# Two gated layers with attention and experts: folded query weights, residual in PSUM, choice by thresholds, a second layer in two streams

### What is the reference?

```python
x = x + tanh(g_xattn[0]) * L0_xattn(layernorm(x), ctx, ...)   # q = xWq+bq, k = ctxWk+bk, softmax(qk/sqrt(8)), v, Wo
x = x + tanh(g_ffn[0])   * L0_ffn(layernorm(x), ...)
x = x + tanh(g_xattn[1]) * L1_xattn(ctx, layernorm(x), mask, ...)
x = x + tanh(g_ffn[1])   * L1_ffn(layernorm(x), ...)

# L0_ffn: every one of 8 experts takes the 256 tokens of all 2048 that give it the highest probability
Sm = softmax(xf @ Wr + br); G, idx = top_k(Sm.T, 2048 // 8)
mid = silu(xf[idx] @ W_up[group] + b_up)           # 341 hidden, two experts share an up weight
y = zeros.at[idx].add(G * (mid @ W_down + b_down))

# L1_ffn: 2 shared and 16 routed experts of 64 hidden; every token takes its best 4
shared = gelu(xt @ shared_up) @ shared_down
routed = (gelu(xt @ routed_up) * gate_of_top4) @ routed_down
```

### Which lines change?

- Queries are no longer computed: the query weights (centred) are multiplied into the keys, once, and scores are products of these keys with the normalised rows plus one. The scores for the maxima stay in fp32r; the scores proper are one fp32 product in place of three fp32r products.
- The first attention's residual is added by an identity product in PSUM, from transposed x loaded from memory. Statistics are read from PSUM. Router logits are eight more columns of the same product, scaled by the inverse deviation; the rows of the blocks that are not owned are not normalised a second time.
- Inverse deviations are exp(-0.5 ln(v)) on ScalarE in place of a power on GpSimd.
- The expert choice: own tokens are ranked among themselves for each expert; every 16th rank gives a threshold, counted against the others' tokens; a second round places the cut among the 16 between. Sixteen comparisons of 256 columns and eight counts replace 64 counts.
- Up products of both layers are plain fp32; the hi and lo parts of weights and rows, and their loads, are gone.
- The second layer goes tile by tile in two streams with their own banks; its residuals and the final sum stay in PSUM.
- The pipelines of the first layer's blocks are two deep instead of three; the lists of all engines are new.

```diff
-DEPTH = 3
+DEPTH = 2
...
+TURN1, SCORE1, MAX1, SUM1 = (TP, PQ), (ST0, ST1), (SM0, SM1), (PV, SU)
...
-            def queries(layer, b):
-                s = 128 * layer_tiles(layer)
...
-                fill(PQ)(pe.matmul(bank[PQ][:, 0:s], w(f"wq{layer}"), XT[:, b, 0:s], start=True, stop=True))
+            def keys_by_weights(layer):
+
+                is_read(pe, TP, "WQ", layer)
+                if layer == 0:
+                    pe.wait_ge(kh_done, 1)
+                    for c in range(NC):
+                        k, r = (ST0, ST1, SM0, SM1)[c], slice(32 * c, 32 * c + 32)
+                        may_fill(pe, k, "KW", 0)
+                        fill(k)(pe.matmul(bank[k][:], WQA[r, 0, :], KH[0][r, :], start=True, stop=True,
+                                          tile_position=(32 * c, 0)))
+                    return
...
-                    pe.matmul(o, K_hi[:, at, r], Q_hi[:, n % DEPTH, 0:s], start=True, stop=False)
-                    pe.matmul(o, K_lo[:, at, r], Q_hi[:, n % DEPTH, 0:s], start=False, stop=False)
-                    pe.matmul(o, K_hi[:, at, r], Q_lo[:, n % DEPTH, 0:s], start=False, stop=False)
+                    pe.matmul(bank[k][:], KW[:, b, r], XT[:, b % DEPTH, :], start=True, stop=False)
...
+            def project(b):
...
+                pe.wait_ge(xb_done, b + 1)
+                for k, tiles in ((PQ, (0, 1)), (SU, (2, 3))):
+                    may_fill(pe, k, "O", 0, b)
+                    for i, j in enumerate(tiles):
+                        o, t = bank[k][:, XW * i:XW * i + XW], slice(128 * j, 128 * j + 128)
+                        pe.matmul(o, XBT[:, S * b + 128 * j:S * b + 128 * j + 128], w("ident", E0), start=True, stop=False)
+                        if k == PQ and i == 0:
+                            is_read(pe, PV, "PV", 0, b)
+                        ins = pe.matmul(o, AT[:, b % 2, t], w("wo0", E0), start=False, stop=True)
+                    fill(k)(ins)
...
-                pool.tensor_tensor(rstd[:, t], vare[:, t], minus_half[:, 0:ln_tiles(a)], ALU.pow)\
-                    .then_inc(rstd_done[(a, b)], 1)
+                link(act.activation(log_var[:, at], mv[:, at, 1], ACT.Ln, bias=eps[:, 0:1]))
+                act.activation(rstd[:, at], log_var[:, at], ACT.Exp, scale=-0.5).then_inc(rstd_done[(a, b)], 1)
...
-                act.activation(unread_a[:, n % UNREAD, :], TAB[:, S * b:S * b + S], ACT.Sign, bias=npv[:, a:a + 1],
-                                   scale=BELOW_ONE, accum_out=ranks[:, b, a:a + 1]).then_inc(counted_act, 1)
...
-                dve.tensor_scalar(unread_d[:, n % UNREAD, :], TAB[:, S * b:S * b + S], pv[:, s:s + 1], None, ALU.is_gt, ALU.add,
-                                  accum_out=ranks[:, b, s:s + 1]).then_inc(counted_vec, 1)
...
+            def own_beats(u):
...
+                for e in (2 * u, 2 * u + 1):
+                    for j in range(OT):
+                        dve.scalar_tensor_tensor(beats[:, e, j, :], PRW[:, e, :], P0[:, j, e:e + 1], ties[:, j, :],
+                                                 ALU.subtract, ALU.is_lt).then_inc(beats_done, 1)
...
+            def pick(part):
...
+                link(dve.scalar_tensor_tensor(picked[:], RK[:], target, TAB[:, 0:OWN], ALU.is_equal, ALU.mult,
+                                              accum_out=cut[:, part:part + 1]))
+                link(dve.tensor_scalar(cuts[:, part, :], w("seg_factor"), cut[:, part:part + 1], None, ALU.mult))
...
+            def count_segment(part, k):
...
+                dve.tensor_scalar(unread[:, counts[0] % UNREAD, 0:t1 - t0], TAB[:, t0:t1], cuts[:, part, k:k + 1], None,
+                                  ALU.is_gt, ALU.add, accum_out=beaten[:, part, k:k + 1]).then_inc(counted_seg, 1)
...
-                pe.matmul(o, hi, XT_hi[:], start=True, stop=False)
-                pe.matmul(o, lo, XT_hi[:], start=False, stop=False)
-                fill(k)(pe.matmul(o, hi, XT_lo[:], start=False, stop=True))
+                fill(k)(pe.matmul(bank[k][0:fn, 0:OWN], wup[:, g, f0:f0 + fn], XT1[:, 0, :], start=True, stop=True))
...
+            def project1(j):
...
+                pe.matmul(bank[k][:, 0:D], ident, X2B[:, j, :], start=True, stop=False)
+                is_read(pe, SUM1[j], "PV", 1, j)
+                fill(k)(pe.matmul(bank[k][:, 0:D], AT1[:, j, :], w("wo1"), start=False, stop=True))
...
-                    pe.matmul(o, wup1_hi[:, rows_of], XT_hi[:], start=True, stop=False)
-                    pe.matmul(o, wup1_lo[:, rows_of], XT_hi[:], start=False, stop=False)
-                    fill(k)(pe.matmul(o, wup1_hi[:, rows_of], XT_lo[:], start=False, stop=True))
+                k = ST0 + c % 2
+                may_fill(pe, k, "UP1", c)
+                fill(k)(pe.matmul(bank[k][:, 0:OWN], wup1[:, 128 * c:128 * c + 128], XT1[:, 2, :], start=True, stop=True))
```

The order of VectorE around the choice and in the second layer is now (stage:part:block):

```diff
+        PK:0:0 RP:3:3 CS:0:0 PX:0:3 CS:0:1 CS:0:2 RL:0:0 CS:0:3 FL:0:0 PK:1:0 CS:1:0 RL:1:0 CS:1:1 CS:1:2
+        CS:1:3 FL:1:0 G0:0:0 BD:0:0 BD:1:0 LS:2:0 XB:0:0 LS:2:1 LA:2:0 V:1:0 LA:2:1 XB:1:0 SM:4:0 NM:1:0
+        SM:4:1 NM:1:1 WG:1:0 WG:1:1 LS:3:0 LS:3:1 LA:3:0 LA:3:1 R1:0:0 R1:0:1 GA:0:0 TG:0:0 SG:3:0 SG:0:0
+        SG:7:0 SG:2:0 SG:1:0 SG:6:0 SG:5:0 SG:4:0 FA:0:0 FA:1:0""",
```

More of the change, by code:

```diff
@@ L143, in bank_uses @@
     for name, a, b in stages:
-        if name == "LN":
-            use(TP, name, a, b)
+        if name == "WQ":
+            use(TP, name, a)
         elif name == "K":
+            use(PQ, name, a)
+        elif name == "WR":
+            use(PQ, name, a)
+        elif name == "KW" and a == 0:
+            for c in range(NC):
+                use((ST0, ST1, SM0, SM1)[c], name, a)
+        elif name == "KW":
             use(PQ, name, a)
@@ L181, in bank_uses @@
         elif name == "UP1":
-            for c in thirds(a):
-                use(ST0 + c % 2, name, c)
+            use(ST0 + a % 2, name, a)
         elif name == "SG":
[L185 to L188, removed]
-    return uses
-def thirds(part):
-    return range(CH1 // 3 * part, CH1 // 3 * part + CH1 // 3)
+            use(PV + a % 2, name, a)
+    return uses
 def spread(ap, axis, n):
@@ new lines, in build @@
+        vec_chain, act_chain, pool_chain = sem("vec_chain"), sem("act_chain"), sem("pool_chain")
+        x1_done = sem("x1_done")
+        lgs_done = {b: sem(f"lgs_done{b}") for b in range(B)}
+        e0_done = {b: sem(f"e0_done{b}") for b in range(B)}
+        p0_done = {b: sem(f"p0_done{b}") for b in range(B)}
+        px_done = [sem(f"px_done{b}") for b in range(B)]
+        beats_done, counted_seg = sem("beats_done"), sem("counted_seg")
+        flag_done = [sem("flag_done0"), sem("flag_done1")]
@@ L563, in inverse_sums @@
-                act.activation(inverse, inverse, ACT.Exp, scale=-1.0).then_inc(rs_done, 1)
+                k = SUM1[b] if layer else SU
+                is_full(act, k, "PV", layer, b)
+                if layer == 0 and b >= 2:
+                    is_full(act, SU, "O", 0, b - 2)
+                inverse = AT1[:, b, :] if layer else AT[:, b % 2, :]
+                sums = bank[k][:, 128:256] if layer else bank[k][:]
+                ins = act.activation(inverse, sums, ACT.Ln, bias=no_key[:, 0:1])
@@ L565, in hidden0 @@
+                if layer:
+                    link(ins)
+                else:
+                    ins.then_inc(read_out[k], 1)
+                    is_read(act, k, "PV", 0, b)
+                act.activation(inverse, inverse, ACT.Exp, scale=-1.0).then_inc(rs_done[(layer, b)], 1)
             def hidden0(i):
@@ L658, in values, with router_weights @@
+            def router_weights(part):
+                may_fill(pe, PQ, "WR", part)
+                if part == 0:
+                    pe.wait_ge(centre_done, 1)
+                    fill(PQ)(pe.matmul(bank[PQ][:, 0:E0], centre[:], w("wr0"), start=True, stop=True))
+                    return
+                pe.wait_ge(w_in[PROJECT], 16)
+                is_read(pe, PQ, "WR", 0)
+                fill(PQ)(pe.matmul(bank[PQ][:, 0:E0], w("wo0t"), w("wr0"), start=True, stop=True))
             def values(layer):
-                pe.wait_ge(w_in[LATE if layer else EARLY], 16)
+                pe.wait_ge(w_in[LAYER1 if layer else MASKING], 16)
+                pe.wait_ge(ctx4_done, 1)
@@ new lines, in scores_for_max @@
+            def scores_for_max(part, b):
+                if part < TB:
+                    layer, k, at = 0, SM0 + part % 2, b
+                    if part == 0:
+                        pe.wait_ge(xr_done[(0, b)], 1)
+                        pe.wait_ge(kr_act, 1)
+                        pe.wait_ge(kr_vec, 1)
+                        pe.wait_ge(mask_done[(0, b)], 1)
+                        pe.wait_ge(w_in[MASKING], 16)
+                    t = slice(128 * part, 128 * part + 128)
+                    rows, masks = XR[:, b % DEPTH, t], shift[0][:, b, t]
+                else:
+                    layer, k, at = 1, MAX1[b], B
+                    pe.wait_ge(xr_done[(2, b)], 1)
```

(131 more changed lines are left out.)

1343 lines of the change are left out of this document (652 added, 691 removed).

### What does the profiler show before the change?

One profiled execution on the slowest core, in us unless ns is written; L12 is line 12 of the kernel. 1 busy time (PEld: TensorE's weight loads), 2 busy tenths in 40 slices (PEclk: granted clock), 3 DMA queues, 4 the chain that ended last, 5 costly groups with the idle time before them and its releaser, 6 DMA issues. The chain is left out here.

```text
span 168.7 us, 2012 instructions; the slowest of 8 cores (162.1 to 168.7 us)
## 1 busy us (share of the span) xinstructions
PE 125.6 (74%) x583; PEld 80.3 (48%) x583; DVE 110.0 (65%) x343; ACT 73.7 (44%) x161; POOL 37.3 (22%) x52
## 2 busy tenths in 40 slices
PE   4909479457699799769899950589987492768993
PEld 1306135213454664368675640468753161466673
DVE  4189964174968889978577697989974403452321
ACT  3401114204073866724456699687970132163000
POOL 1132494492720029203000007200003000200000
PEclk9985859969999999965678997556999999955559
DMA  6999789700000000000000000000000000000001
GB/s 142 214 312 266 215 161 262 266 21 0 4 0 0 0 0 4 0 4 0 0 0 4 0 0 0 0 0 2 0 2 2 4 0 0 0 0 0 4 0 31
DMA packets 7482, 8.10 MB, mean 48 GB/s; under 512 B 454, under 2 KB 6670, under 8 KB 7439
## 3 DMA queue, kind: packets, MB, share of 16 engines
q1 hardware_dynamic: 6271, 6.41, 14.2%
q0 software_dynamic: 672, 1.29, 4.0%
q10 hardware_dynamic: 528, 0.26, 0.5%
HBM read 7.83 MB, written 0.13 MB: 47 GB/s over the span
## 5 line engine op out<-in xcount | busy, mean ns | idle before, releaser
L615 ACT ACTIVATE unread_a<-TAB,npv 128x512 bf16<-128x512 f32 x34 | 24.0, 708 | 0.2
L1209 DVE TENSOR_SCALAR_CACHE_REDUCE unread_d<-TAB,pv 128x512 bf16<-128x512 f32 x30 | 20.6, 739 | 0.9 <-ACT TAB L607 0.9
L428 POOL TENSOR_SCALAR vare<-mv 128x4 f32<-128x4 f32 (+1 forms) x10 | 2.4, 236 | 73.0 <-DVE mv L974 73.0
L650 PE MATMUL bank<-W,XN 128*128 128x128 f32 x36 | 8.2, 351 | 13.2 <-DVE XN L379 13.2
L528 ACT ACTIVATE XT<-bank 128x512 f32<-128x512 f32 (+1 forms) x10 | 5.5, 551 | 27.2 <-PE bank L650 27.2
L550 ACT ACTIVATE PT<-bank 128x512 f32<-128x512 f32 (+1 forms) x20 | 11.1, 556 | 11.7 <-PE bank L720 7.0
L997 DVE TENSOR_REDUCE mx<-bank 128x16 f32<-128x512 f32 x18 | 11.9, 684 | 6.4 <-PE bank L691 6.4
L379 DVE TENSOR_SCALAR XN<-X,mv,rstd 128x128 f32<-128x128 f32 x36 | 12.3, 406 | 3.7 <-issue 3.3
L838 PE MATMUL bank<-idle 128*128 128x512 bf16 x40 | 12.1, 444 | 3.2 <-DVE mv L974 2.1
L650 PEld LDWEIGHTS bank<-W,XN 128*128 128x128 f32 x36 | 5.7, 173 | 17.9 <-issue 12.0
L789 PE MATMUL bank<-wdn,MID 128*128 128x256 f32 (+1 forms) x48 | 14.0, 446 | 0.0
(11 more groups left out here) (168 smaller groups left out, 283.3 us busy)
## 6 DMA issues: line engine op xcount, KB each, us to landing
wdn<-in_w_down SPq DMA_DIRECT2D x2, 512.0 KB
W<-in_weights SPq DMA_DIRECT2D x1, 974.0 KB, 14.1
X<-in_x SPq DMA_DIRECT2D x3, 256.0 KB, 10.3
TAB<-in_w_up SPq DMA_DIRECT2D x1, 682.0 KB, 9.0
wup_hi<-in_w_up POOLq DMA_DIRECT2D x1, 682.0 KB, 11.6
wup_hi<-in_w_up POOLq DMA_DIRECT2D x1, 576.0 KB, 13.4
wup<-in_w_up SPq DMA_DIRECT2D x1, 576.0 KB, 10.3
wdn<-in_w_dn SPq DMA_DIRECT2D x1, 576.0 KB, 11.2
```

Source lines behind the costliest of these rows:

```text
L615: act.activation(unread_a[:, n % UNREAD, :], TAB[:, S * b:S * b + S], ACT.Sign, bias=npv[:, a:a + 1], scale=BELOW_ONE, accum_out=ranks[:, ...
L650: ins = pe.transpose(bank[TP][:, 128 * j:128 * j + 128], XN[:, n % DEPTH, j, :], ident)
L1209: dve.tensor_scalar(unread_d[:, n % UNREAD, :], TAB[:, S * b:S * b + S], pv[:, s:s + 1], None, ALU.is_gt, ALU.add, accum_out=ranks[:, b, s ...
```

### How long did it take before?

| What | Value |
|---|---|
| time, median of 2 runs | 170.97 us (170.7 to 171.24) |
| the profiled execution | 170.73 us |
| its span, slowest core (cores: 162.1 to 168.7) | 168.7 us |
| PE / PEld busy | 125.6 / 80.3 us |
| DVE / ACT / POOL busy | 110.0 / 73.7 / 37.3 us |
| HBM read | 7.83 MB |

### What did the forecast say?

TensorE's remaining first-layer work was to bound up to the selection, then a chain of latencies in the second layer's first part: 171 - 20 (first layer) - 6 (second layer) = 145 us, range 133 to 158.

### Faster or slower?

The edit saved 25.4% of the run time.

| Kernel | Median | Ratio to the kernel before | 95% interval |
|---|---|---|---|
| before | 170.98 us (10 runs) | 1 | |
| changed | 129.32 us (11 runs) | 0.7456 | 0.7409 to 0.7503 |

The kernel became 41.7 us faster; forecast were 26, and a range that ended at 133. The medians here are of all runs, the ratios of undisturbed runs alone (of the changed kernel 127.1 us, of before about 170.5), so the two differ by a point. The profiled execution after spans 125.0 us on its slowest core (122.6 to 125.0), against 168.7 before.

What follows compares the result with a forecast made beforehand.

Steps and rivals of the forecast that it cites:

- the time ahead of the last block's output product: First layer up to about 94 us: early stall 4 us and leaner early work 2 us were to go.
- early stall: Before TensorE's first value product: the 4.4 us wait, with VectorE behind a late mask, should go, counted as 4 us.
- leaner early work: Early first layer: less work there was to save 2 us.
- The 14 us between the last block and the selection: First layer's end, 94 to 123.5 us: TensorE's remaining work then bounds, and 14 of 29.5 us go.
- The counts' own sizes: Choice of tokens: 8 counts about 6 us, 16 comparisons 6 us; some 32 us of ScalarE and VectorE freed.
- The serial steps after the last probabilities: End of the choice of tokens: a count, a choice, four counts and a flag, about 7 us against the gain.
- The second layer: The 45 us after the selection: query step, bias pass and slow power leave, two streams overlap, about 6 us less.
- The 1.9 us for plain fp32 in its ending: Second layer's final 19.7 us: four passes in place of three cost 1.9 us, roughly repaid by a shorter ending.
- The way to the other side: First layer serialised by shared banks and two buffers, keeps 124 us; half-clock fp32 lengthens the rest: 174 us; slower 0.03.

### Why was the prediction wrong?

The direction and the kind of the gain were right, the size was not: forecast 26 us, measured 41.7.

**Main cause.** TensorE had about the same work at full clock in both kernels, 101.8 us before and 99 to 103 after. The changed one lets it stand less (15.8 us idle in place of 43.1) and keeps its clock up: busy time is 109.2 us in place of 125.6, and most of that difference is half clock. No single part did this alone. In the changed kernel 56 counts put back cost 15.7 us and the query step put back 12.0. In the kernel before, 55 of its 64 counts taken away gave 2 us by the medians and 3 to 5 us in their own stage. With the order of down products and of GpSimd's work changed as well, the same 55 counts were worth 10.8 us. In the counts' place stood the last block's chain through VectorE, GpSimd and ScalarE, with half clock behind its gap. That this chain alone hid them is argued from the timeline: filling its gap gave 3.4 us where 8 to 11 were expected, and a like wait opened at another block. No run took apart the residual in PSUM, the router's columns in the output product, or the inverse deviation on ScalarE.

**The step that failed: the time ahead of the last block's output product, put at 6 us.** The prediction let the early stall (TensorE waiting for its first value product behind a late mask) bring 4 us and leaner early work 2, and had no term for waits and half clock between the first value product and 94 us. Measured, the last output product ends 23.0 us earlier on the slowest cores (96.9 and 73.9 us) and 17 us earlier by the median of the cores. The first value product comes 8.5 us earlier, 8 by the median. From there to the last output product the slowest core took 61.3 us and now takes 46.8, with the same work (46.5 and 46.3): 7.9 us of half clock and 6.4 of idle time went. On the other cores 8 to 11 us went, most of it idle time. The largest part shown by a run is the query step: with it alone put back into the changed kernel the last output product ends at 85.9 us on the slowest core, 12.0 later, though its place in the lists may be a part of that.

**The 14 us between the last block and the selection were right.** Of the 29.5 us from 94 us to the selection 14 were to go. The last output product ends at 96.9 us on the slowest core, and from there to the selection every core took 26.6 us before and takes 13.5 to 13.6 now: 13.1 us less. That TensorE would bound the first layer holds too: its up products done twice, 5.2 us of TensorE, cost 4.6 us. The selection forecast near 103 us stands at 87.4 because what lies ahead of it shrank more.

**The early stall was not what it was taken for.** The 4.4 us wait behind the late mask was there on two of the eight cores, 1.2 us on a third, and the other five had their first value product no sooner. Moving the mask alone, in the kernel before with nine counts, gave 2.9 us by the medians, 1.6 by the fastest executions. The query step alone was worth 12 us where it was put back in the changed kernel: its own products are 3.4 us of that, and 4.8 are new idle time.

**The counts' own sizes were right, their effect alone was not.** Eight counts took 5.3 us and sixteen comparisons 6.5, forecast 6 and 6. Freed engine time is not saved time: in the kernel before, 22.8 us less of ScalarE gave 2 to 5 us of 171.

**The serial steps after the last probabilities** take the forecast 7 us (from 80.6 us, when ScalarE begins to copy the last probabilities into the table, to 87.4), but cost nothing: TensorE runs up and down products beside them without a gap.

**The second layer** was put at 6 us less, and took 41.4 and then 33.6 us on the slowest cores, 43.6 and then 32.2 by the median: 8 to 11 us less. Of the 7.8 us on the slowest cores 5.4 are idle time and 1.4 half clock. The 1.9 us for plain fp32 in its ending were priced at half clock, and the ending's mean clock rose from 0.59 to 0.80: the up products there took 11.2 us in three passes each and take 8.4 plain. No run took two streams, statistics in PSUM or fp32 products apart, so how these share the gain stays open.

**The way to the other side,** shared banks and two buffers that serialise the first layer, did not come about: TensorE idles 0.5 us from the first value product to the last block's output product.

**The clock.** With one gap of 4.14 us set into the changed kernel the six down products and eight output products after it ran at 0.50, from 62.1 to 68.4 us on one core, 1.00 before and 1.00 from 70 us on, and the kernel took 7.3 us more. By the Trainium skill, page "TensorE: Matmul & The Clock Gate", section "What's actually happening", the array's clock is gated by how busy TensorE has recently been and is at full or half rate; the trace agrees, 2.4 GHz ahead of the gap and 1.2 behind it.

### What carries over to other kernels?

- Multiply TensorE's busy time by its granted clock, stage by stage and from the first stage on, before asking what a change removes. If the work is a good deal below the span, the gain lies in idle time and half clock, and TensorE work that removes waits can pay. Leaving out the filling products (40 before, some 0.22 us each at full clock; 6 after), this kernel does some 3 to 8 us more of it and is 42 us faster. Once TensorE is fed, more work costs its length: 5.2 us of it took 4.6.
- A load taken away from an engine is worth what the next wait behind it leaves. Take the suspect out of the old kernel and put it into the new one: here the two gave 2 to 5 us for 55 counts and 16 us for 56. Hand-offs between engines should go together with the load.
- Look at all cores before a stage is priced. A wait read on the slowest core, 4.4 us, was missing on five of eight.
- A gap costs its length and the half clock after it, here 4.1 us and 1.5 to 3.2.

### What did the runs show of the hardware?

VectorE and GpSimd held each other up. Four normalisings of 128x128 took 1.11 us alone, and 3.38, 3.41 and 3.37 us in three kernels in which GpSimd's subtraction of 2.65 to 2.69 us had begun just before; in the kernel before:

```profile
103.67 2.66 POOL L475 TENSOR_TENSOR wup_lo<-wup,wup_hi 128x1152 fp32r<-128x1152 f32 x1
103.80 3.38 DVE L379 TENSOR_SCALAR XN<-X,mv,rstd 128x128 f32<-128x128 f32 x4 [0.90 <-issue]
```

Of the 36 normalisings of that kernel the shortest took 327 ns, the longest 2,730 ns. When the subtraction was moved 18 us ahead, the delay moved with it to another block. By the Trainium skill, page "SBUF — State Buffer", section "SBUF: two separate sides", the two share a pair of ports, and of a VectorE instruction in a two-port mode and a GpSimd instruction the one that starts first holds the pair to its end while the other is blocked; the single long instruction, as long as the subtraction, agrees. The changed kernel has no such subtraction.

After one gap not every core lost the clock for as long: 0.50 to 68.4 us on one, and 0.72 to 0.85 over 64 to 70 us on three others of the same execution.
